# Sixteen transposes of the first group's quantised h moved from TensorE to DMA, and stores of partial weight sums moved ahead of x2 and down-weight loads

## The diff under test

The transposes of group 0 leave TensorE's order and ScalarE's. SyncE issues 16 DMA transposes for them out of kq, among its loads of gate and up weights. The VectorE write into a kq buffer now waits for the DMA transposes that read it. The store of part 6 of the weight sums (t_store 6, called chunk 6's sums) goes ahead of the loads of x2 and of the down weights, and x2_load no longer waits for the last TensorE transpose. One small VectorE sum (mean_sum(1)) comes two steps later. The semaphore counts of later groups are raised to match.

```diff
--- before.py
+++ after.py
@@ -56,7 +56,7 @@
 
 PST_ORDER = (
     "x0 x1 x2 x3 x4 x5 x6 x7 x8 x9 x10 x11 x12 x13 x14 x15 p0 p1 p2 p3.0 m0 p3.1 p4 p5 p6 p7 p8 p9 r0 p10 "
-    "r1 p11 r2 r3 p12 p13 r4 r5 p14 r6 p15 r7 r8 r9 r10 r11 r12 r13 m1 r14 r15 k0 k1 k2 k3")
+    "r1 p11 r2 r3 p12 p13 r4 r5 p14 r6 p15 r7 r8 r9 r10 r11 r12 r13 m1 r14 r15")
 
 
 def _bank_uses(order, parts):
@@ -71,7 +71,7 @@
 
 
 PSA = _bank_uses(PSA_ORDER, {"q": 4, "s": 2, "w": 1, "v": 1})
-PST = _bank_uses(PST_ORDER, {"x": 1, "p": 2, "r": 1, "m": 1, "k": 4})
+PST = _bank_uses(PST_ORDER, {"x": 1, "p": 2, "r": 1, "m": 1})
 N_PSA = len(PSA)
 
 PT_AFTER = {t: t - 4 for t in range(8, 16)}
@@ -674,16 +668,19 @@
 
             def k_trans(g, cc, hf):
                 e.wait_ge(v_kq, 2 * (4 * g + cc) + hf + 1)
-                if g == 1:
+                if g == 0:
+                    e.wait_ge(p_t, PST["r", 15, 0] + 1)
+                elif g == 1:
                     e.wait_ge(p_dn, cc + 1)
                 else:
                     n = 2 * (g - 2) + cc // 2
                     e.wait_ge(p_ds, 7 * n + ((1, 6), (5, 7))[cc % 2][hf])
                     if (cc % 2, hf) == (0, 0):
                         e.wait_ge(v_s, 4 * n + 3)
+                k = h_rounded(cc, hf) if g else kq[(2 * cc + hf) % 3][:].rearrange("p (a x) -> p a x", a=2)
                 for a in range(2):
                     b = 16 * hf + 8 * a
-                    e.dma_start_transpose(out=k_fm[cc][:, b:b + 8, :], in_=h_rounded(cc, hf)[:, a, :]
+                    e.dma_start_transpose(out=k_fm[cc][:, b:b + 8, :], in_=k[:, a, :]
                                           ).then_inc(d_kt[2 * cc + hf], 16)
 
             def t_store(pos):
@@ -739,7 +736,8 @@
                 if c >= 2:
                     e.wait_ge(d_y[c % 2], 16 * (c // 2))
                 else:
-                    e.wait_ge(p_t, PST["k", 3, 3] + 1)
+                    e.wait_ge(d_kt[6], 32)
+                    e.wait_ge(d_kt[7], 32)
                     for i in range(2):
                         e.wait_ge(d_x2s[i], 16 * 8)
                 e.dma_start(out=x2l[c % 2][:], in_=scr_x2[c * 128:(c + 1) * 128, :]
@@ -859,8 +857,16 @@
             gu_load(6)
             gu_load(7)
             t_store(2)
-            for i in range(8, 11):
-                gu_load(i)
+            gu_load(8)
+            gu_load(9)
+            k_trans(0, 0, 0)
+            k_trans(0, 0, 1)
+            k_trans(0, 1, 0)
+            gu_load(10)
+            k_trans(0, 1, 1)
+            for cc in (2, 3):
+                k_trans(0, cc, 0)
+                k_trans(0, cc, 1)
             t_store(3)
             gu_load(11)
             gu_load(12)
@@ -869,11 +875,11 @@
             gu_load(14)
             t_store(5)
             gu_load(15)
+            t_store(6)
             x2_load(0)
             x2_load(1)
             for i in range(4):
                 dt_load(i)
-            t_store(6)
             t_store(7)
 
             for w in range(2):
@@ -1093,16 +1099,6 @@
                                   stop=(p == 2))
                 mm.then_inc(p_t, 1)
 
-            def trans_k(c, q):
-
-                hh = 2 * c + q // 2
-                e.wait_ge(v_kq, hh + 1)
-                ps = pst("k", c, q)
-                for j in range(8):
-                    b = 8 * (q % 2) + j
-                    mm = e.transpose(ps[:, j, :], kq[hh % 3][:, b * 128:(b + 1) * 128], eye[:])
-                mm.then_inc(p_t, 1)
-
             def attnv(t):
                 if t == 0:
                     e.wait_ge(a_pa, PSA["v", 15, 0] + 1)
@@ -1154,7 +1150,8 @@
 
             def down(g):
                 for cc in range(4):
-                    e.wait_ge(a_t, PST["k", cc, 3] + 1)
+                    for hf in range(2):
+                        e.wait_ge(d_kt[2 * cc + hf], 32)
                     if cc == 2:
                         e.wait_ge(v_h, 32 * 2)
                     if cc == 0:
@@ -1269,7 +1266,7 @@
 
             def down1(n):
                 g, q = n // 2 + 1, n % 2
-                e.wait_ge(d_kt[4 * q], 32 * g)
+                e.wait_ge(d_kt[4 * q], 32 * (g + 1))
                 if n == 0:
                     e.wait_ge(g_wd, 16)
                 if n < 4:
@@ -1292,7 +1289,7 @@
...
@@ -1492,46 +1489,30 @@
             gateup(0, 7, 1)
             gateup(0, 7, 2)
             gate(0, 7, 3)
-            trans_k(0, 0)
-            trans_k(0, 1)
             up(0, 7, 3)
             gateup(1, 0, 0)
-            trans_k(0, 2)
-            trans_k(0, 3)
             gateup(1, 0, 1)
             gate(1, 0, 2)
-            trans_k(1, 0)
-            trans_k(1, 1)
             up(1, 0, 2)
             gateup(1, 0, 3)
             gate(1, 1, 0)
-            trans_k(1, 2)
-            trans_k(1, 3)
             up(1, 1, 0)
-            trans_k(2, 0)
-            trans_k(2, 1)
             gate(1, 1, 1)
-            trans_k(2, 2)
-            trans_k(2, 3)
             up(1, 1, 1)
             gateup(1, 1, 2)
             gateup(1, 1, 3)
             for i in range(0, 4):
                 gateup(1, 2, i)
-            trans_k(3, 0)
             gateup(1, 3, 0)
-            trans_k(3, 1)
             for i in range(1, 4):
                 gateup(1, 3, i)
             for i in range(0, 3):
                 gateup(1, 4, i)
-            trans_k(3, 2)
             gateup(1, 4, 3)
             for i in range(0, 4):
                 gateup(1, 5, i)
             for i in range(0, 3):
                 gateup(1, 6, i)
-            trans_k(3, 3)
             gateup(1, 6, 3)
             for i in range(0, 4):
                 gateup(1, 7, i)
@@ -1682,12 +1663,6 @@
                 e.activation(out=wm[:, a:z], in_=psC1[:, 512 * (n % 2):512 * (n % 2) + z - a],
                              func=AF.Copy, bias=0.0, scale=1.0 / (E * INNER)).then_inc(a_t, 1)
 
-            def k_out(c, q):
-                n = PST["k", c, q]
-                e.wait_ge(p_t, n + 1)
-                e.activation(out=k_fm[c][:, 8 * q:8 * q + 8, :], in_=psT[n % 2][:], func=AF.Copy,
-                             bias=0.0, scale=1.0).then_inc(a_t, 1)
-
             def wprime(et):
                 n = PSA["w", et, 0]
                 if et == 0:
@@ -2162,33 +2137,21 @@
             silu(0, 7, 2)
             h_round(0, 1, 0)
             h_round(0, 1, 1)
-            k_out(0, 0)
-            k_out(0, 1)
             silu(0, 7, 3)
             silu(1, 0, 0)
-            k_out(0, 2)
-            k_out(0, 3)
             silu(1, 0, 1)
             h_round(0, 2, 0)
             h_round(0, 2, 1)
             silu(1, 0, 2)
-            k_out(1, 0)
-            k_out(1, 1)
             h_round(0, 3, 0)
             h_round(0, 3, 1)
-            k_out(1, 2)
-            k_out(1, 3)
             silu(1, 0, 3)
-            k_out(2, 0)
-            k_out(2, 1)
             silu(1, 1, 0)
             silu(1, 1, 1)
             ternary_pass(36)
             silu(1, 1, 2)
             ternary_store(36)
             stage_load(87)
-            k_out(2, 2)
-            k_out(2, 3)
             silu(1, 1, 3)
             ternary_pass(37)
             silu(1, 2, 0)
...
@@ -2480,7 +2439,7 @@
                 hh = 2 * (4 * g + cc) + hf
                 e.wait_ge(a_th, hh + 1)
                 if g == 0 and hh >= 3:
-                    e.wait_ge(p_t, PST["k", (hh - 3) // 2, 2 * ((hh - 3) % 2) + 1] + 1)
+                    e.wait_ge(d_kt[hh - 3], 32)
                 out, x = kq[hh % 3][:], h[cc][:, hf * 2048:(hf + 1) * 2048]
                 if g >= 1:
                     out, x = h_rounded(cc, hf), x.rearrange("p (a x) -> p a x", a=2)
@@ -2502,6 +2461,8 @@
                 a21, a22 = qx[:, c1, 0:4, :], qx[:, c1, 4:8, :]
                 s1, s2, s4 = (Sg[q][:, j, :, :] for j in range(3))
                 e.wait_ge(a_t, len(PST))
+                for j in (2, 5):
+                    e.wait_ge(d_kt[j], 32)
                 if g == 2 and q == 0:
                     for j in (2, 3):
                         e.wait_ge(d_g8[j], 16 * 4)
@@ -2522,7 +2483,7 @@
...
@@ -2839,10 +2800,10 @@
             gate_times_up(0, 4, 1)
             ln2_stats(13)
             ln2_stats(14)
-            mean_sum(1)
             gate_times_up(0, 4, 2)
             ln2_scale(13)
             ln2_out(12)
+            mean_sum(1)
             gate_times_up(0, 4, 3)
             ln2_out(13)
             ln2_stats(15)
```

More of the change, by code:

```diff
@@ L79 @@
 N_LN2A = 6
-N_KPE = 4
-def kt_uses(hh):
-    return sum(1 for j in range(2 * N_KPE, hh + 1) if j % 3 == hh % 3)
 def p_slot(t):
@@ L1294, in down2 @@
                 g, q = n // 2 + 1, n % 2
-                e.wait_ge(d_kt[4 * q + 1], 32 * g)
+                e.wait_ge(d_kt[4 * q + 1], 32 * (g + 1))
                 product("X", q, a_block(4 * g + 2 * q, 1), block(1, 0), False)
@@ L1311, in down4 @@
                 e.wait_ge(v_yp, 6 * n + 4)
-                e.wait_ge(d_kt[4 * q + 3], 32 * g)
+                e.wait_ge(d_kt[4 * q + 3], 32 * (g + 1))
```

(18 more changed lines are left out.)

## What the kernel has to compute

```python
def _act_quant(x):
    scale = 127.0 / jnp.clip(jnp.max(jnp.abs(x), axis=-1, keepdims=True), 1e-05)
    return jnp.clip(jnp.round(x * scale), -128.0, 127.0) / scale      # rounded values

def _weight_quant(w):
    scale = 1.0 / jnp.clip(jnp.mean(jnp.abs(w)), 1e-05)
    return jnp.clip(jnp.round(w * scale), -1.0, 1.0) / scale

def _bitlinear(x, w):
    return jnp.einsum('bsi,oi->bso', _act_quant(x), _weight_quant(w))

def _L0_ffn_ref(x, w_gate, w_up, w_down):       # x [.., 1024], gate and up to 4096, down to 1024
    gate = jax.nn.silu(_bitlinear(x, w_gate))
    up = _bitlinear(x, w_up)
    return _bitlinear(gate * up, w_down)

x = x + _L0_attn_ref(_layernorm(x), ...)
x = x + _L0_ffn_ref(_layernorm(x), ...)
```

## Where the time went without the edit

| | |
|---|---|
| time, median of 3 | 1141.36 us (1136.24 to 1165.61) |
| profiled execution, its own time | 1137.94 us |
| span of its slowest core | 1136.4 us |
| busy: PE, DVE, ACT, POOL | 95%, 65%, 55%, 33% of the span |
| DMA | 248.66 MB, mean 219 GB/s |
| 16 evictions of the transposes (ACT, L1688) | 1019 ns median each, first start 609.9 us, last 711.5 us |

### Profiler output for the unedited kernel

How to read it: one execution, slowest core, us unless ns; L and a number is a source line. 1 busy time by engine, 2 the same in 40 slices (tenths; PEclk the granted TensorE clock), 3 DMA queues, 4 the chain that set the end, 5 groups by cost and what they waited for, 6 DMA issues and landing times.

```text
span 1136.4 us, 17622 instructions; the slowest of 8 cores (1115.2 to 1136.4 us)
## 1 busy us (share of the span) xinstructions
PE 1074.1 (95%) x5608; PEld 503.7 (44%) x5608; DVE 741.0 (65%) x1045; ACT 630.3 (55%) x671; POOL 378.5 (33%) x307
## 2 busy tenths in 40 slices
PE   5897999999999999998799999997999999999998
PEld 2553444444444445543344444443444444444443
DVE  3558936799849898456866766560566765667642
ACT  1375999767657669835769645511444524544300
POOL 0360111466545411055755766159900000000000
PEclk9898999999999999999999999999999999999999
DMA  9999787778887888879756596749745388440753
GB/s 280 326 230 263 255 269 260 252 257 268 260 262 251 291 277 264 272 232 314 228 188 230 167 316 231 232 158 224 211 146 160 102 173 216 149 131 5 166 127 112
DMA packets 114186, 248.66 MB, mean 219 GB/s; under 512 B 57648, under 2 KB 57648, under 8 KB 101808
## 3 DMA queue, kind: packets, MB, share of 16 engines
q1 hardware_dynamic: 92784, 126.90, 38.4%
q0 software_dynamic: 13968, 82.89, 23.4%
q10 hardware_dynamic: 7344, 37.75, 10.3%
HBM read 201.41 MB, written 37.75 MB: 210 GB/s over the span
## 4 chain that ended last, share of the span: by engine, by line
PE 63%; DMA 12%; issue 7%; POOL 5%; DVE 5%; SPq 4%; ACT 3%; ACTq 0%; DVEq 0%; POOLq 0%
PE psA L1178 9%; PE psC L1178 8%; PE psC L1114 7%; PE psA L1259 6%; PE psC L1259 6%; PE psA L1041 5%; PE psA L1146 5%; PE psA L1134 4%; PE psA L1014 4%; DMA scr_w<-wt 3%; PE psA L1078 2%; PE psA L1052 2%; SPq L686 2%; POOL stg L419 2%; DMA stg<-wg_r 2%
## 5 line engine op out<-in xcount | busy, mean ns | idle before, releaser
L1134 PE MATMUL psA<-wt,qx 128*128 128x512 fp8e4 x512 | 122.0, 381 | 6.8 <-DMA wt<-scr_tu 4.1
L1146 PE MATMUL psA<-wt,qx 128*128 128x512 fp8e4 x512 | 121.6, 380 | 6.4 <-DVE h L2457 6.4
L1041 PE MATMUL psA<-xn_fm,qx 128*128 128x512 bf16 x512 | 116.2, 385 | 10.7 <-ACT S_sb L1654 7.2
L455 POOL TENSOR_TENSOR wt<-wt 128x1024 fp8e4<-128x1024 fp8e4 (+1 forms) x28 | 69.2, 2490 | 101.3 <-DMA scr_w<-wt 61.8
L1661 ACT ACTIVATE stg<-stg 128x2048 f32<-128x2048 f32 x48 | 91.5, 1907 | 13.0 <-DMA stg<-wg_r 12.0
L2457 DVE SCALAR_TENSOR_TENSOR h<-psA,sclu,sg 128x512 f32<-128x512 f32 x64 | 47.8, 749 | 58.5 <-PE psA L1146 34.0
L419 POOL TENSOR_SCALAR stg<-stg,wm,wnm 128x2048 f32<-128x2048 f32 x36 | 74.4, 2067 | 33.8 <-DMA stg<-wd_r 11.0
L1041 PEld LDWEIGHTS psA<-xn_fm,qx 128*128 128x128 bf16 x512 | 50.1, 99 | 71.8 <-issue 15.9
L1146 PEld LDWEIGHTS psA<-wt,qx 128*128 128x128 bf16 x512 | 49.8, 98 | 67.6 <-issue 9.8
L1134 PEld LDWEIGHTS psA<-wt,qx 128*128 128x128 bf16 x512 | 49.3, 98 | 65.0 <-issue 9.9
L1756 ACT ACTIVATE sg<-psA,sclg 128x512 f32<-128x512 f32 x64 | 43.2, 682 | 56.9 <-PE psA L1134 50.9
(11 more groups left out here) (212 smaller groups left out, 2015.2 us busy)
## 6 DMA issues: line engine op xcount, KB each, us to landing
stg<-wg_r POOLq DMA_DIRECT2D x32, 1024.0 KB, 8.3
stg<-wu_r POOLq DMA_DIRECT2D x32, 1024.0 KB, 7.5
stg<-wd_r ACTq DMA_DIRECT2D x29, 1024.0 KB, 9.9
wt<-scr_tg SPq DMA_DIRECT2D x32, 512.0 KB, 7.1
wt<-scr_w SPq DMA_DIRECT2D x32, 512.0 KB, 4.3
xs<-x SPq DMA_DIRECT2D x16, 512.0 KB, 17.0
x2r<-x SPq DMA_DIRECT2D x16, 512.0 KB, 7.3
scr_x<-x2r SPq DMA_DIRECT2D x16, 512.0 KB, 6.7
```

The costliest lines, as they stand in the source:

```text
L455: op = e.tensor_tensor(out=ring(k)[:, a:z], in0=x[:, a:z], in1=y[:, a:z], op=ALU.subtract, saturate=False)
L1041: mm = e.matmul(ps[:, kk * 512:(kk + 1) * 512], qx[:, t, jc, :], xn_fm[:, jc, ks:ks + 512], start=(jc == 0), stop=(jc == NE - 1))
L1134: mm = e.matmul(psA[cc % 2][:, 0:512], qx[:, c, ic, :], gt[i][:, ic * 512:(ic + 1) * 512], start=(ic == 0), stop=(ic == NE - 1))
L1146: mm = e.matmul(psA[cc % 2][:, 512:1024], qx[:, c, ic, :], ut[i][:, ic * 512:(ic + 1) * 512], start=(ic == 0), stop=(ic == NE - 1))
```

## On the chip

The edit saved 1.2% of the run time.

The kernel after takes 1124.95 us (median of four runs, 1123.03 to 1130.48). The ratio to the kernel before is 0.9875, with a 95% interval of 0.9839 to 0.991: about 14 us less. In the profiled executions the slowest core went from 1136.4 to 1122.1 us.

The account below looks back on a forecast made before the run. It took TensorE to bound the kernel from 605 to 727 us and summed 7.1 + 2.3 + 7 - 1.5, about 15 us, off about 1139 us, giving 1123 us, range 1114 to 1134.

Parts of the forecast that it names:

- The transposes, forecast at 7.1 us: Gate and up products, 605 to 727 us: 128 transposes cost TensorE about 7.1 us, which leaves the path.
- a first wait of 2.3 us: Before the group's first transpose: TensorE's 2.29 us wait for the quantised h also leaves the path.
- less 1.5 us: Deducted in the sum; the text allows 1 to 2 us for VectorE waiting for a kq buffer.
- a delay of 10 us is hidden: SyncE's queue: loads wanted some 27 us after issue, so about 10 us of delay from DMA transposes should be hidden.
- The way feared to end slower: Transposes contend with weight traffic, average 4 us, hold the queue 64 us, weights 30 us late: about 1157 us; slower 0.04.
- the 16 evictions counted for nothing: ScalarE isn't the bound, so the 16 us of evictions leaving it count for nothing by themselves.
- The queue order, forecast at 7 us: Chunk 6's sums stored first put the queue on time; 7 of 9 us of x2 wait and clock dip counted.
- the short wait for down weights: Down-weight loads still hang on the last ternary stores, which move with TensorE, so their short wait stays.
- GpSimd can go on to chunk 7 while the products run: With chunk 6's sums stored first, GpSimd proceeds to chunk 7 during the products; no separate size given.

## Afterwards

### Why the prediction's total held and several of its terms did not

**Main cause.** The 14 us (ratio 0.9875) are three gains. Taking the transposes off TensorE is the largest. The transposes and the mean sum together give 9.2 us in the mean core (1129.7 to 1120.5 us, with the stores left in their old place), and about the same, 9.1 us, with the stores moved (1127.0 to 1117.9 us). The small mean sum is 1.8 to 3.3 us of that: the stretch of the trace in which it stands is 1.8 us shorter with it in the new place, and putting it back alone raised the mean core by 3.3 us (1117.9 to 1121.2 us). That leaves 6 to 7.4 us for the transposes. The order of the stores adds 2.6 us (1120.5 to 1117.9 us; 2.1 us in cores 4 to 7 over four executions of each).

**The transposes, forecast at 7.1 us plus a first wait of 2.3 us, less 1.5 us.** Their rate was right: 16 hold TensorE for 0.89 us, and the same 128 added back onto the finished kernel cost 4.1 us in the mean core and 8.0 us in the slowest. The first wait was the mistake. It was counted as gone because it stood in front of a transpose, but what made it was the late rounding on ScalarE and VectorE, and the next product waits for the same VectorE queue. Between slice 7 and the down product the kernel before waited 1.8 us for kq and 1.6 us for h in the mean core; the kernel after waits nothing for kq and 4.2 us for h. In core 1 of the kernel after the wait is 5.80 us:

```profile
599.33 3.57 PE L1142 MATMUL psA<-wt,qx 128*128 128x512 fp8e4 x8 [5.80 <-DVE h L2416]
```

VectorE had spent 8.62 us there on three writes of kq which take 1.22 us each where GpSimd is idle:

```profile
589.90 8.62 DVE L2446 TENSOR_SCALAR kq<-h 128x2048 bf16<-128x2048 f32 x3
598.45 0.74 DVE L2416 SCALAR_TENSOR_TENSOR h<-psA,sclu,sg 128x512 f32<-128x512 f32 x1
```

All of TensorE's waits in that stretch came to 5.7 us in the mean core before and to 7.4 us after, where the forecast had them fall by 0.8 us (2.3 less 1.5). The 7.1 us of transposes less 1.7 us of longer waits is near the 5.0 us by which the stretch became shorter.

Of these waits 1.3 us are for up weights, which the kernel before did not have there. The forecast said that such loads are wanted some 27 us after their issue and that a delay of 10 us is hidden. For the first load issued behind the DMA transposes (slice 3 of group 1) it failed: before, it was issued 27.0 to 31.3 us ahead of its first product and landed in 4.8 to 5.7 us; after, it was issued only 15.4 to 17.4 us ahead and took 10.0 to 16.3 us, and in four cores TensorE waited 0.5 to 1.9 us for it. Both the late issue and the slow landing were needed for that. About half of the 1.3 us (0.7 us) fell on an earlier load issued at 572.8 to 577.2 us, over 20 us before the first DMA transpose, so it is not the transposes' doing in the main.

The way feared to end slower, transposes of 4 us each that hold the queue for 64 us, did not occur: they took 1.33 us in the median, and all 16, with the loads between them, 28.6 to 31.5 us in each core. That the 16 evictions counted for nothing was nearly right: put back as idle work they left the slowest core at 1123.5 us, against 1124.3 us, with only two runs behind it.

**The queue order, forecast at 7 us.** The mechanism was read correctly: the late x2 load held VectorE, and VectorE held TensorE at the start of group 2. With the stores moved, the first 48 matmuls there fell from 15.9 us (mean of eight cores; 19.5 us in the slowest, from which the term was taken) to 10.6 us in every core. The step that failed is that the short wait for down weights "stays". In the mean core it was 0.6 us before, 1.9 us in the kernel after, and zero in that kernel with the stores put back, whose down product takes 55.3 us instead of 57.4 us. So of 5.5 us won at group 2 (16.1 to 10.6 us), 2.1 us were paid in the down product and 0.5 us just ahead of it, which leaves 2.9 us by these traces, near the 2.6 us of the timed runs. The traces show a little of it as a later issue of the first down-weight load (0.8 us against 0.1 us after the store that it waits for) and more as a slower transfer (8.5 us to landing against 6.3 us).

A second step, "GpSimd can go on to chunk 7 while the products run", was counted as free, and with the transposes still on TensorE it isn't. There GpSimd's sums ran beside VectorE's clips of the down weights. With only the stores moved, the last clips went from 1.34 us up to 4.6 us, TensorE waited for silu, and the whole move brought 2.7 us in the mean core (ratio 0.9978, 0.9932 to 1.0025). With GpSimd's sums held until the last clip, these clips were 1.34 us again and the same move brought 5.7 to 6.7 us (ratio 0.994, 0.9919 to 0.9961). In the kernel after this collision isn't what shortens the gain: a core's twelve clips take 23.9 us with the early stores and 23.8 us without.

**The mean sum, not priced at all.** The sum of a few values that was moved by two steps stands nowhere in the forecast's sum. It is worth 1.8 us by the traces and up to 3.3 us by the times of the mean core. In its old place its two subtractions of 128x1 elements took 1.70 and 1.60 us beside GpSimd's sums, in the new place 0.16 us.

**Why the total came out.** The forecast was 1123 us against 1124.95 us measured, and in part that is luck. It took its terms from the slowest core, where the wait for x2l was longest, overstated both named parts (7.9 against 6 to 7.4 us, 7 against 2.6 us in the mean core), and left out a third of 2 to 3 us. Also, the slowest core gained more than the mean one (14 against 11.8 us over the timed runs). A total that fits does not confirm its parts.

The Trainium skill bears on VectorE's slow instructions. Its page "SBUF — State Buffer", section "Who interferes with whom", says that VectorE and GpSimd share one pair of SBUF ports under an exclusive lock, taken by VectorE instructions in a 2-port mode and contended for by those with two SBUF inputs. For the latter this case's traces agree: the 128x1 subtraction lasted until GpSimd's sum ended (1.70 against 0.16 us). For the clips and the writes of kq they show the slowing and not the mode in which these ran.

### What to carry to other kernels

When a change frees a helper engine, look at what that engine will then run beside, not only at what it unblocks: with only the stores moved, 3 to 4 us of a gain of about 6 us went into GpSimd's sums slowing VectorE's clips, and a wait of one cheap engine for another can be a useful barrier. When stores are moved ahead in a queue, price the loads that now follow them: here those of the down weights took back 2.1 of 5.5 us. A wait in front of a removed instruction goes only if nothing behind it needs the same producer. Read a stall in all cores before pricing it, and price every line of a diff, small instructions on a busy queue too.

### What the runs showed of the hardware

A VectorE instruction slows by GpSimd's work far out of proportion to its own size. Over the 96 clips of the kernel before (128x2048 f32, 12 in each of 8 cores), the 37 with no GpSimd instruction beside them took 1.337 us in the median and 1.341 us at most; the 59 with one took 2.495 us in the median and up to 4.675 us, though a few of them still 1.34 us. The writes of kq went from 1.22 to 3.02 us, and a 128x1 subtraction from 0.16 to 1.70 us.

TensorE's granted clock fell after its longer waits. In the kernel before it was 0.78 of full speed in the mean of 795 to 805 us, after the 6.78 us wait, and four matmuls took 1.86 us instead of 1.03 us: for part of that stretch it ran at the 1.2 GHz level.

```profile
795.00:805.00 10.00, 9.48 (x36) 3.94 (x37) 3.05 (x5) 3.00 (x5) 10.00 (x3) 0.78 1.04 260
805.00:815.00 10.00, 10.00 (x48) 4.56 (x47) 5.96 (x8) 4.91 (x10) 10.00 (x4) 1.00 0.66 184
```

The columns are the stretch, its length, busy time of TensorE, weight loads, VectorE, ScalarE and GpSimd (instructions), granted clock, DMA share and GB/s. After the 5.80 us wait of the kernel after, eight matmuls took 3.57 us instead of 1.89 us; after its waits of 1.9 us they took 1.89 us. So a wait of 5 to 7 us cost about 2 us more than its length. Between these it was not uniform: behind the mean sum of the kernel before seven cores waited 3.0 to 3.2 us, and the next eight matmuls took 3.56 and 3.57 us in two of them (granted clock 0.50) and 1.89 us in five (1.00).
